# The first stage's output projection in parts, one step later, and filler products in TensorE's waits

### What does this kernel compute?

```python
# layer 0: attention with 8 heads of 32, masked by adj
attn = softmax(where(adj == 0, -inf, q @ k.T / sqrt(32)))
x = x + (attn @ v).reshape(b, n, 256) @ Wo.T + bo
# layer 1: deg * (h @ Wi.T + b) + adj @ (h @ Wj.T)
# layer 2: four GAT heads, a GAT output layer, a feed-forward pair, a layer norm
# layer 3: a GAT head, concat([attention @ h, h])
```

### What does the change do?

The transposed `Wo` and the attention output get high and low parts (in tiles of the third stage that are free here). The output product of a group becomes twelve fp32r products and moves one step on: behind the transposes of the next group's first bank of probabilities, ahead of the values. The transposes of the second bank move behind the values. VectorE makes the parts between the second and third maximum, and adds to `x` between the keys and the copy of the second bank. Thirty products of ones are put at the start, and products of the identity by the mask (128x512, bf16) into the first and last steps of the third stage.

```diff
# setup: parts of the output weights
+        att0T_hi, att0T_lo = outT_hi, outT_lo
+        woT_hi, woT_lo = (part[:, :, :, :].rearrange("p k c n -> p k (c n)") for part in (uT_hi, uT_lo))
...
+                nc.vector.tensor_copy(woT_hi, wo_rows).then_inc(weights_dve, 1)
+                dve.wait_ge(weights_dve, 5)
+                nc.vector.tensor_tensor(woT_lo, wo_rows, woT_hi.bitcast(FP32), ALU.subtract).then_inc(weights_dve, 1)
# VectorE, first stage
                     last.then_inc(k_ready, 1)
+                if o:
+                    dve.wait_ge(o_full, go + 1)
+                    dve.wait_ge(pre[0].bias, go + 1)
+                    nc.vector.tensor_tensor(x_group(go), bank[3][:, :].rearrange("p (c d) -> p c d", c=G), x_group(go),
+                                            ALU.add).then_inc(pre[0].x, 1)
                 if b:
                     probs_T(1)
                 pre_dve(dve, 0, at)
...
                 if f:
                     if positive(g):
                         dve.wait_ge(p0_ready, g * 4)
-                    for r in range(4):
-                        top(r)
+                    top(0)
+                    top(1)
+                if b:
+                    dve.wait_ge(aT_ready, gb + 1)
+                    if positive(gb):
+                        dve.wait_ge(o_full, gb)
+                    nc.vector.tensor_copy(att0T_hi[:, :, :, :], att0T[:, :, :, :]).then_inc(aT_parts, 1)
+                    dve.wait_ge(aT_parts, gb * 2 + 1)
+                    nc.vector.tensor_tensor(att0T_lo[:, :, :, :], att0T[:, :, :, :], att0T_hi[:, :, :, :].bitcast(FP32),
+                                            ALU.subtract).then_inc(aT_parts, 1)
+                if f:
+                    top(2)
+                    top(3)
...
-                if b:
-                    dve.wait_ge(o_full, gb + 1)
-                    dve.wait_ge(pre[0].bias, gb + 1)
-                    nc.vector.tensor_tensor(x_group(gb), bank[3][:, :].rearrange("p (c d) -> p c d", c=G), x_group(gb),
-                                            ALU.add).then_inc(pre[0].x, 1)
# TensorE, start and first stage
+            pe.wait_ge(pool_setup, 1)
+            for _ in range(30):
+                nc.tensor.matmul(bank[0][:, 0:N], ones_r[:, :], ones_r[:, :], start=True, stop=True)
...
                 if b:
                     probs_T(0)
-                    probs_T(1)
+                if o:
+                    pe.wait_ge(aT_parts, go * 2 + 2)
+                    for c in range(G):
+                        for k in range(KC):
+                            for src, w in ((att0T_hi, woT_hi), (att0T_hi, woT_lo), (att0T_lo, woT_hi)):
+                                last = nc.tensor.matmul(bank[3][:, c * D:(c + 1) * D], src[:, k, c, :], w[:, k, :],
+                                                        start=(k == 0 and src is att0T_hi and w is woT_hi),
+                                                        stop=(k == KC - 1 and src is att0T_lo))
+                    last.then_inc(o_full, 1)
                 if f:
...
                     values(0)
                     values(1).then_inc(v_full, 1)
                 if b:
+                    probs_T(1)
                     probs_T(2)
...
                     scores(0)
                     scores(1)
-                if b:
-                    pe.wait_ge(aT_ready, gb + 1)
-                    for c in range(G):
-                        for k in range(KC):
-                            last = nc.tensor.matmul(bank[3][:, c * D:(c + 1) * D], att0T[:, k, c, :], woT[:, k, :],
-                                                    start=(k == 0), stop=(k == KC - 1))
-                    last.then_inc(o_full, 1)
# TensorE, third stage
+                def idle_work(t, n, i):
+                    if at.t == t:
+                        for _ in range(n):
+                            nc.tensor.matmul(bank[i][:, :], ident_bf[:, :], hide2[:, :, :], start=True, stop=True)
...
+                idle_work(0, 5, 7)
...
+                idle_work(1, 14, 7)
+                idle_work(NG + 3, 3, 1)
...
+                idle_work(NG + 2, 7, 1)
+                idle_work(NG + 3, 12, 1)
+                idle_work(NG + 4, 9, 1)
```

More of the change, by code:

```diff
@@ L189, in build_program @@
                     sb_0(f"w{w}T_{part}", [N, KC, D], F32R) for w in "qkv" for part in ("hi", "lo")]
-                woT = sb_0("woT", [N, KC, D])
                 hT_hi = sb_0("hT_hi", [N, KC, G, N], F32R)
@@ L376, in build_program @@
         aT_ready = sem("aT_ready")
+        aT_parts = sem("aT_parts")
         o_full = sem("o_full")
@@ L582, in value_bias @@
                 dve.wait_ge(weights_T, 4)
-                nc.vector.tensor_copy(woT[:, :, :], bank[7][:, :].rearrange("p (c o) -> p c o", c=2)).then_inc(weights_dve, 1)
+                wo_rows = bank[7][:, :].rearrange("p (c o) -> p c o", c=2)
+                nc.vector.tensor_copy(woT_hi, wo_rows).then_inc(weights_dve, 1)
+                dve.wait_ge(weights_dve, 5)
+                nc.vector.tensor_tensor(woT_lo, wo_rows, woT_hi.bitcast(FP32), ALU.subtract).then_inc(weights_dve, 1)
                 dve.wait_ge(rows_loaded, ROWS_LOADED)
@@ L652, in step0 @@
                 b, gb, pb = at.group(1)
+                o, go, _ = at.group(2)
                 def probs_T(r):
@@ L706, in step0 @@
                     dve.wait_ge(rT_ready, gb + 1)
-                    if positive(gb):
-                        dve.wait_ge(o_full, gb)
                     nc.vector.tensor_tensor(att0T[:, :, :, :], bank[2][:, :].rearrange("p (k c n) -> p k c n", k=KC, c=G),
@@ L1289, in value_bias @@
                 pe.wait_ge(dve_setup, BV_DONE)
-                pe.wait_ge(weights_dve, 5)
+                pe.wait_ge(weights_dve, 6)
                 for k in range(KC):
-                    last = nc.tensor.matmul(bank[2][:, 0:D], bv_wide[:, k, :], woT[:, k, :], start=(k == 0), stop=(k == KC - 1))
+                    for part in (woT_hi, woT_lo):
+                        last = nc.tensor.matmul(bank[2][:, 0:D], bv_wide[:, k, :], part[:, k, :].bitcast(FP32),
+                                                start=(k == 0 and part is woT_hi), stop=(k == KC - 1 and part is woT_lo))
                 last.then_inc(weights_T, 1)
@@ L1666, in step2 @@
                     head(0)
+                idle_work(NG + 1, 3, 1)
+                idle_work(NG + 2, 3, 1)
                 if l:
@@ L1670, in step2 @@
                     head(1)
+                idle_work(NG + 4, 3, 1)
                 if s:
                     last_hT()
+                idle_work(0, 8, 7)
                 if f:
@@ L1676, in step2 @@
                     out_product(0)
+                idle_work(NG + 2, 2, 1)
+                idle_work(NG + 3, 2, 1)
+                idle_work(NG + 4, 2, 1)
                 if s:
@@ L1698, in step2 @@
                     project(1)
+                idle_work(NG, 9, 1)
                 if s:
```

### Where does the old version spend its time?

The page is one execution under the profiler, slowest core; times in us unless marked ns, Lnnn a source line. Parts: engine busy times, 40 slices in busy tenths (PEclk is TensorE's granted clock), DMA queues, the critical chain, the costliest instruction groups (busy, mean ns, idle before and its releaser), DMA issues.

```text
span 1442.6 us, 32369 instructions
## 1 busy us (share of the span) xinstructions
PE 1372.7 (95%) x11669; PEld 1238.8 (86%) x11733; DVE 1133.1 (79%) x2732; ACT 1012.6 (70%) x3245; POOL 357.6 (25%) x684
## 2 busy tenths in 40 slices
PE   7999999999989998899999999999999999999974
PEld 6888888888879997788998889889898888988973
DVE  5788888777758776678888888888888888887764
ACT  5888888888855545667777776777777777777743
POOL 2222222222226663103122221221212212121111
PEclk9999999999989999999999999999999999999997
DMA  7500000000000000000000000000000000000000
GB/s 252 172 2 2 2 2 2 2 2 2 2 1 1 2 1 1 1 2 2 16 8 16 9 8 16 9 16 8 9 16 9 16 8 9 16 9 13 12 15 22
DMA packets 23999, 25.68 MB, mean 18 GB/s; under 512 B 1952, under 2 KB 23200, under 8 KB 23712
## 3 DMA queue, kind: packets, MB, share of 16 engines
q1 hardware_dynamic: 23120, 23.54, 5.1%
q10 hardware_dynamic: 720, 0.07, 0.0%
HBM read 15.21 MB, written 8.39 MB: 16 GB/s over the span
## 4 chain that ended last, share of the span: by engine, by line
PE 78%; ACT 14%; issue 4%; DVE 3%; DMA 0%; POOL 0%; SPq 0%; ACTq 0%; DVEq 0%; POOLq 0%
PE bank L1530 10%; PE bank L1502 7%; PE bank L1328 6%; PE bank L1515 4%; PE bank L1351 4%; PE bank L1429 4%; PE bank L1298 4%; PE bank L1603 3%; PE bank L1562 3%; PE bank L1336 3%; PE bank L1416 2%; PE bank L1407 2%; PE bank L1462 2%; PE bank L1464 2%; PE bank L1463 2%
## 5 line engine op out<-in xcount | busy, mean ns | idle before, releaser
L1003 ACT ACTIVATE probs<-bank,negtop 128x128 f32<-128x128 f32 x512 | 185.6, 413 | 48.6 <-DVE negtop L717 48.6
L1530 PE MATMUL bank<-wout_hi,headsT_hi 128*128 128x258 f32 x512 | 153.8, 300 | 0.0
L1530 PE MATMUL bank<-wout_lo,headsT_hi 128*128 128x258 f32 x512 | 145.1, 283 | 0.0
L1530 PE MATMUL bank<-wout_hi,headsT_lo 128*128 128x258 f32 x512 | 144.9, 283 | 0.0
L309 POOL TENSOR_TENSOR var_eps<-mv,eps_tile 128x2 f32<-128x2 f32 x96 | 35.5, 370 | 432.5 <-DVE mv L295 432.5
L1515 PE MATMUL bank<-probsT,whs 128*128 128x128 f32 x1024 | 138.0, 279 | 0.2 <-ACT probsT L1175 0.2
L1003 ACT ACTIVATION_READ_ACCUMULATOR probs<-bank,negtop 128x1 f32 x512 | 129.1, 252 | 0.0
L1515 PEld LDWEIGHTS bank<-probsT,whs 128*128 128x128 f32 x1024 | 126.0, 194 | 0.9 <-ACT probsT L1175 0.4
L783 DVE TENSOR_TENSOR headsT_lo<-em,headsT_hi 128x512 fp32r<-128x512 f32 x128 | 110.9, 866 | 6.7 <-ACT headsT_hi L1155 5.6
L533 POOL TENSOR_TENSOR var_y<-mv_y,eps_tile 128x2 f32<-128x2 f32 x32 | 6.8, 211 | 436.5 <-DVE mv_y L907 436.5
L325 ACT ACTIVATE h<-x_all,shift,rstd 128x256 f32<-128x256 f32 x192 | 104.9, 597 | 8.1 <-POOL shift L315 8.0
(11 more groups left out here) (250 smaller groups left out, 4559.5 us busy)
## 6 DMA issues: line engine op xcount, KB each, us to landing
x_all<-in_x SPq DMA_DIRECT2D x32, 256.0 KB, 2.8
out_x<-x_all SPq DMA_DIRECT2D x32, 256.0 KB, 2.1
wh<-in_L_gnn_W_heads SPq DMA_DIRECT2D x2, 512.0 KB, 8.7
a_heads<-in_L_gnn_a_heads SPq DMA_DIRECT2D x1, 1024.0 KB, 11.8
wout<-in_L_gnn_W_out SPq DMA_DIRECT2D x1, 1024.0 KB, 11.2
raw<-in_L_gnn_W SPq DMA_DIRECT2D x1, 512.0 KB, 4.2
ffn<-in_L_gnn_w SPq DMA_DIRECT2D x2, 256.0 KB, 6.8
probsT<-in_L_gnn_Wq SPq DMA_DIRECT2D x1, 256.0 KB, 3.8
```

What stands on the lines that cost most here:

```text
L1003: last = nc.scalar.activation(probs[:, r, i, :], bank[4 + r][:, i * N:(i + 1) * N], ACT.Exp, bias=negtop0[:, r, i:i + 1], scale=float(DH) ...
L1530: last = nc.tensor.matmul(bank[5 + c][:, 0:D + 2], src[:, i, o, c, :], w[:, k, :], start=(k == 0 and src is headsT_hi and w is wout_hi), s ...
```

### How long did it take before?

| | |
|---|---|
| median of 3 runs | 1442.74 us (1439.64 to 1443.42) |
| profiled execution | 1444.35 us, span 1442.6 us |
| TensorE matmul busy | 1372.7 us, 95% |
| VectorE busy | 1133.1 us, 79% |
| ScalarE busy | 1012.6 us, 70% |
| chain that ended last | PE 78%, ACT 14%, issue 4%, DVE 3% |

### Faster or slower?

New time over old: 1.0105, so slower.

| | before | after |
|---|---|---|
| median | 1443.1 us (1439.64 to 1443.68, 6 runs) | 1457.09 us (1456.77 to 1460.51, 6 runs) |
| ratio after to before | | 1.0105, 95% interval 1.0092 to 1.0118 |
| span of the profiled run | 1442.6 us | 1455.0 us |

A forecast was written before the change was run, and what follows sets the result against it. The prediction took a closed loop through VectorE's fourth-bank copy, attention, scores and projections to bound the first-stage step. 1442.7 + 24.6 - 7 gave 1460, lowered to 1458 us; range 1436 to 1470.

The forecast's parts named there:

- The ring: First stage: second bank transposed later, so VectorE's fourth-bank copy starts near 243.03 instead of 241.96, lengthening the step by 1.07 us.
- The size: First stage: 18 steps with a late product grow 1.07 us, 14 without one lose 0.38; together 24.6 us.
- the projections: First stage, TensorE: query and key projections after the scores, put at 3.07 us.
- the values: First stage, TensorE: the values ahead of the second bank's transposes, put at 1.53 us.
- the way from the second bank's transposes to their copy: First stage: the second bank of probabilities, last term before VectorE's copy, put at about 0.5 us.
- The late product: First stage, VectorE: work between the copies of the second and fourth banks, put at 0.69 us.
- the saving of the output product: First stage, TensorE: output product falls from 1.64 us to about 1.53 in parts, saving only 0.1 us a step.
- What set the old step: First stage: TensorE's order is tied to VectorE; reciprocal sums are transposed only after the fourth bank of probabilities is copied.
- the alternative that the forecast named: First stage: TensorE not waiting for the fourth copy, 5 us shorter, clock 8 more, 1430 us; chance 0.2 faster by over 0.3%.
- The fillers: Start, turn to the third stage and last 43 us: products on constants help the clock, some 7 us won.
- The total: Whole kernel: 1442.7 + 24.6 - 7 = 1460 us, lowered to 1458; chance 0.73 slower by over 0.3%.
- a slack: Whole kernel: the order of VectorE may slip together better than summed, so 1458 us instead of 1460.

### Why was the prediction right, and which of its terms were off?

The kernel became 14 us slower, and the main cause is a ring through VectorE's copies of the probabilities, that is, a chain of waits through several engines whose length sets the step. The change put the output product and the values ahead of the transposes of the second bank, so VectorE copied that bank late, did its statistics and the late product (work for a later stage, in 18 of the steps) after it, and copied the fourth bank late; TensorE waited for that copy up to 1.01 us a step (17.6 us in 18 waits between 60 and 300 us), and the step of the first stage grew from 12.28 to 13.25 us, or to 12.52 where there is no late product. The move of the transposes alone, in the kernel before, made it 29 us slower; moving the late product behind both copies in the changed kernel took 0.73 us off nearly every step that has one.

**The ring: right.** The forecast expected the later transposes of the second bank to push VectorE's copies, the last of which TensorE waits for, and added up that stretch from the end of the scores to the fourth copy. In the changed kernel that stretch is 245.22 - 235.47 = 9.75 us; the forecast had 9.85.

**The size: a little too large.** It expected +1.07 us in steps with a late product and +0.38 in the others, 24.6 us in all; measured are +0.97 and +0.24, and 19.8 us for the stage. The largest of the terms that were off are the projections, put at 3.07 us and measured at 2.98, the values (1.53, measured 1.46) and, the other way, the way from the second bank's transposes to their copy (0.5, measured 0.64). The late product, put at 0.69, holds 0.73 of the ring. Behind the projections' term stands the saving of the output product, put at 0.1 us. From the end of the scores to the first bank's transpose it was 4.71 us with the float32 product and is 2.98 without, so that product cost 1.73 and not the 1.64 that the forecast read; in parts it adds 1.45 between the first and the second bank (3.33 us, against 1.88 where only the values stand there). The saving is 0.27 to 0.28 us, and it shortens the ring by so much: with the transposes moved alone and the product left in float32 the steps took 13.52 us against 13.25.

**What set the old step: only half seen.** The forecast tied the old step to the fourth copy. In the trace before, TensorE's transposes of the reciprocal sums do start 0.15 us after that copy ends (241.96 + 0.68, and 242.79), as in the changed kernel (231.97 + 0.68, and 232.80), where the wait is listed. But ahead of the copy stood the reciprocal, and that waited 0.23 us for ScalarE's exponentials, not for the second copy. In the timeline before:

```profile
234.26 0.37 ACT L1003 ACTIVATE probs<-bank,negtop 128x128 f32<-128x128 f32 x1 [1.52 <-DVE negtop L717]
...
241.24 0.66 PE L1351 MATMUL bank<-consts,probs 128*128 128x128 f32 x4
...
242.79 0.63 PE L1399 MATMUL bank<-consts,rwide 128*128 128x128 f32 x4
```

The old ring runs from the scores (done at 233.18) to the first exponential (1.08 us), through ScalarE to the last transposes of probabilities (6.98), and from there, with VectorE's reciprocal and copy beside TensorE's work, back to the scores (4.22, done again at 245.46): 12.28 us. No output product is in it. Therefore the alternative that the forecast named, a first stage 5 us shorter if the copy is not waited for, does not come about either: with the late product behind both copies and the statistics ahead of the first of them, both engines waited for the last exponentials again and the step was 12.25 us against 12.28, 1 us in 31 steps. The parts save TensorE 0.27 us a step where its products are not what ends last.

**The fillers: right in the sum; a cost at the start was left out.** Some 7 us were expected from the clock, the start included, for the fillers, products on constants whose results nobody uses. The third stage with its turn and the drain won 2.9 and 6.6 us, and the start lost 2.1; alone, in the kernel before, the fillers gave 6.3 us, and these two stretches took the same 787.3 and 79.8 us. The start's lines are, after (timeline):

```profile
1.71 6.66 PE L1297 MATMUL bank<-ones_r 128*128 128x128 f32 x30 [1.71 <-POOL wh_f L512]
8.17 3.21 PE L1304 MATMUL bank<-consts,probsT 128*128 128x128 f32 x16
...
18.78 0.63 PE L1319 MATMUL bank<-consts,h 128*128 128x128 f32 x4 [0.98 <-DVE kT L673]
...
23.04 0.39 PE L1350 MATMUL bank<-hT_hi,wqT_hi 128*128 128x256 f32 x1
```

The weights' transposes started at 5.61 us before and at 8.17 after: at 5.61 the thirty products were still running. The Trainium skill says, in "TensorE: Matmul & The Clock Gate", section "Step-by-step: what each phase is for", that matmuls stay in program order; the trace agrees, the transposes stood 2.56 us behind the products. But this is not what the start lost. The values of the first step begin at 16.20 us, against 16.17 before: the first projections took 2.99 us in place of 4.46, at a clock of 1.00 from 10 to 20 us against 0.83. With the fillers alone the second step's projections began at 21.43 us, 0.46 later than before; in the changed kernel they began at 23.04. The other 1.6 us are the parts of `Wo`, as the trace with the fillers alone shows beside this one: VectorE makes the low part ahead of the first keys, and TensorE waits 0.98 us for these in place of 0.28; the bias of the values takes twice as many products, and from it to the scores it is 0.86 us longer. The forecast had no term for this. What the fillers are worth at the start is not shown: in the kernel with the transposes moved alone, which has none and whose clock was 1.00 there, the second step's projections began at 19.90 us.

In the third stage the fillers stand in real waits. Where it begins, the window of 20 us shows this, first before, then after (columns: length, busy PE, PEld, DVE, ACT, POOL, PEclk, DMA):

```profile
560.00:580.00 20.00, 11.63 (x51) 8.94 (x52) 12.44 (x21) 12.11 (x29) 2.52 (x5) 0.80 0.00 1
```

```profile
580.00:600.00 20.00, 16.63 (x92) 10.78 (x92) 11.85 (x20) 12.17 (x29) 2.52 (x5) 1.00 0.00 0
```

TensorE busier by 5 us, the clock 1.00 in place of 0.80, that is without stretches at the lower level of 1.2 GHz. The Trainium skill, in "TensorE: Matmul & The Clock Gate", section "What's actually happening", calls the throttled clock the default, which activity releases; the two windows agree.

**The total.** 24.6 - 7 gave 1460 and was rounded down to 1458 for a slack that had no row behind it; 1457.09 was measured. The slack took the forecast nearer by luck. Of the terms, the first stage's loss was overstated by 5 us; the 7 were near as a sum, since 2.5 us more were won in the third stage and 2 lost at the start.

### What carries over to other kernels?

When a product is moved in an in-order engine, follow what now stands behind it: here a transpose that another engine copies, and that engine's work between two copies became part of the ring. Work that nobody waits for soon (a late product, statistics) belongs behind the last copy that somebody waits for, or in a wait; it is worth as much as its own duration there. And write out the ring that sets the step before shortening a product: one that is not in it gives nothing back, however busy its engine looks. Price the preparation too: the parts of the weights cost 1.6 us once, at the start.

### What did the runs show of the hardware beyond that?

The clock between the stages is not the same in every run of like code. From 420 to 450 us it was 0.94 in the kernel before and 1.00 in the kernel with the fillers alone, whose instructions there are the same; and from 25 to 40 us it was 1.00 in the trace before and in that of the changed kernel, and 0.89 in all four kernels of the experiments, also in the one with the late product moved, though that product begins only later. Differences of 1 to 2 us in such stretches should not be given to an edit. In the first stage's step the four float32 products of 256 columns cost 1.73 us, the twelve fp32r products of the same width that replace them 1.45.
